# The second expert bias of a routed feed-forward tile, gathered and weighed on GpSimd instead of multiplied in on TensorE

### Which function is being tuned?

```python
def _L0_ffn_ref(x, Wg, W1, b1, W2, b2):        # D = 1024, H = 2048, 8 experts
    probs = jax.nn.softmax(xm @ Wg, axis=-1)
    topk_p, topk_i = jax.lax.top_k(probs, 2)
    ...
    for e in range(E):
        h = jax.nn.relu(xs @ W1[e] + b1[e])
        ye = h @ W2[e] + b2[e]
        y = y + (e_sorted == e)[:, None] * ye
    y = y * p_sorted[:, None]
    out = zeros.at[tok_idx].add(y)

x = x + attn_a(_layernorm(x)); x = x + _L0_ffn_ref(_layernorm(x), ...)
x = x + attn_b(_layernorm(x)); x = x + _L0_ffn_ref(_layernorm(x), ...)
```

### What was edited?

The one-hot products on TensorE are gone, and with them `b2_s`, `oh8` and the semaphore that guarded their load; layer 2 starts its banks with its own first product. For each tile GpSimd issues one more indirect DMA (`offset`), which fills a 128x1024 float32 buffer `pb2` with the expert's bias row, the same row in every partition, and GpSimd multiplies the buffer by the token's probability in place (`weigh`). There is one such buffer. The next tile's row is requested behind this tile's scatter, which waits for its eviction. ScalarE no longer evicts layer 2; VectorE does both banks with a multiply and add (`scalar_tensor_tensor`). `tcj` and `tck` move into a part of `mix` to make room.

```diff
-        b2_s = sb("b2_s", (8, D), BF16)
+        pb2 = sb("b2w", (128, D), F32)
...
@@ TensorE, layer2(k)
                     if n > 0:
-                        pe.wait_ge(S["yevA"], n)
                         pe.wait_ge(S["yevV"], n)
-                    if k == 0:
-                        pe.wait_ge(S["ldb2"], 16 * (g + 1))
-                    for m in range(2):
-                        pe.matmul(pb[4 + m][:, :], oh8[0:8, j:j + 1].broadcast_to([8, 128]),
-                                  b2_s[0:8, m * 512:(m + 1) * 512], start=True, stop=False)
...
-                                              start=False, stop=(p == 1 and c == 7))
+                                              start=(p == 0 and c == 0), stop=(p == 1 and c == 7))
@@ ScalarE
-                def yout(k):
-                    ...
-                    act.activation(ysb[k % NY][:, 0:512], pb[4][:, :], AF.Copy,
-                                   scale=pcol[:, j:j + 1]).then_inc(S["yevA"], 1)
...
-                    if k > 0:
-                        yout(k - 1)
-                yout(NTI - 1)
@@ VectorE, routing
+                if g == 0:
+                    v.wait_ge(S["oz"], 16)
...
-                v.tensor_scalar(oh8[0:8, 0:NTI], te[0:8, 0:NTI], ioc_s[0:8, 0:1], None, ALU.is_equal)
...
+                v.tensor_copy(eidx[:, 0:NTI], te[:, 0:NTI])
@@ VectorE, yout(k)
-                    v.tensor_scalar(ysb[k % NY][:, 512:1024], pb[5][:, :], pcol[:, j:j + 1], None,
-                                    ALU.mult).then_inc(S["yevV"], 1)
+                    v.wait_ge(S["yb"], n + 1)
+                    for m in range(2):
+                        ms = slice(512 * m, 512 * (m + 1))
+                        i = v.scalar_tensor_tensor(ysb[k % NY][:, ms], pb[4 + m][:, :], pcol[:, j:j + 1], pb2[:, ms],
+                                                   ALU.mult, ALU.add)
+                    i.then_inc(S["yevV"], 1)
@@ GpSimd
+                def offset(k):
+                    j = tile_of(k)
+                    pool.indirect_dma_start(
+                        out=pb2[:, :], out_offset=None, in_=b2_d,
+                        in_offset=IndirectOffsetOnAxis(ap=eidx[:, j:j + 1], axis=0),
+                        bounds_check=bc_r, oob_is_err=False).then_inc(S["gr"], 16)
+
+                def weigh(k):
+                    j = tile_of(k)
+                    pool.wait_ge(S["gr"], 16 * (NTI * g + k + 1))
+                    pool.tensor_scalar(pb2[:, :], pb2[:, :], pcol[:, j:j + 1], None, ALU.mult).then_inc(S["yb"], 1)
...
+                offset(0)
+                weigh(0)
...
                         pool.wait_ge(S["hmm"], 4 * n + 4)
                         if nx < NTI:
                             weights(nx, 1, 1)
+                        if k >= 2:
+                            weigh(k - 1)
                         if k >= 1 and k + 3 < NTI:
                             bias(k + 3)
                         if k + NX < NTI:
                             tokens(k + NX)
+                    else:
+                        weigh(NTI - 1)
...
                             weights(nx, 2, 1)
-                        pool.wait_ge(S["yevA"], n)
                         pool.wait_ge(S["yevV"], n)
                         scatter(k - 1)
+                        if k < NTI:
+                            offset(k)
```

More of the change, by code:

```diff
@@ L126, in build_nc @@
         cmp, sam = [sb(f"gm{i}", (128, 64), F32) for i in range(2)]
-        tcj, tck = [sb(f"gj{i}", (128, NTI * 8), F32) for i in range(2)]
         te, tsame, wb, wf = [sb(f"gt{i}", (128, 40), F32) for i in range(4)]
-        widx, bidx, xidx, yidx = [sb(f"ix{i}", (128, 40), U32) for i in range(4)]
-        oh8 = sb("oh8", (8, 40), BF16)
+        widx, bidx, xidx, yidx, eidx = [sb(f"ix{i}", (128, 40), U32) for i in range(5)]
         posf, sj, sr, plo, pp, pq = [sb(f"gp{i}", (128, 2 * NT), F32) for i in range(6)]
@@ L153, in build_nc @@
         sE = mix[:, 11 * D + 6240:11 * D + 7488]
+        tcj, tck = sE[:, 0:16 * NTI].bitcast(F32), sE[:, 16 * NTI:32 * NTI].bitcast(F32)
         gz, gex, gpr, goh1, goh2, geq, gtm, gcum = [mix[:, 5 * D + 256 * i:5 * D + 256 * (i + 1)].bitcast(F32)
@@ L287, in build_nc @@
         names = (
-            *[f"lx{i}" for i in range(8)], "ldi", "ldo", "ldw", "ldcv", "ldsut", "ldg", "ldb2", "ldk", "lwv", "lwo", "pfA", "pfB",
+            *[f"lx{i}" for i in range(8)], "ldi", "ldo", "ldw", "ldcv", "ldsut", "ldg", "ldk", "lwv", "lwo", "pfA", "pfB",
             "zm", "oz", "dv", "bar",
@@ L295, in build_nc @@
             "rz", "rexp", "rmask", "rmm", "rte", "rsb", "rsm", "rix",
-            *[f"gw{l}{s}{p}" for l in (1, 2) for s in "AB" for p in (0, 1)], *[f"gb{i}" for i in range(NB)],
+            *[f"gw{l}{s}{p}" for l in (1, 2) for s in "AB" for p in (0, 1)], *[f"gb{i}" for i in range(NB)], "gr", "yb",
             *[f"xg{i}" for i in range(NX)], *[f"ys{i}" for i in range(NY)],
-            "xtp", "xte", "hmm", "hevA", "hevV", "ymm", "yevA", "yevV", "dgD", "ldk2",
+            "xtp", "xte", "hmm", "hevA", "hevV", "ymm", "yevV", "dgD", "ldk2",
             "tw", "tr", "b4w", "b4r", "b5w", "b5r", "b6w", "b6r", "b7w", "b7r",
@@ L461, in layer2 @@
                     s = "AB"[stream(k)]
-                    j = tile_of(k)
                     if n > 0:
-                        pe.wait_ge(S["yevA"], n)
                         pe.wait_ge(S["yevV"], n)
-                    if k == 0:
-                        pe.wait_ge(S["ldb2"], 16 * (g + 1))
-                    for m in range(2):
-                        pe.matmul(pb[4 + m][:, :], oh8[0:8, j:j + 1].broadcast_to([8, 128]),
-                                  b2_s[0:8, m * 512:(m + 1) * 512], start=True, stop=False)
                     pe.wait_ge(S["hevA"], 2 * n + 2)
@@ L1206, in ffn @@
                 v.wait_ge(S["dv"], d.n)
-                tcj3, tck3 = [x[:, :].rearrange("p (j e) -> p j e", e=8) for x in (tcj, tck)]
+                if g == 0:
+                    v.wait_ge(S["oz"], 16)
+                tcj3, tck3 = [x.rearrange("p (j e) -> p j e", e=8) for x in (tcj, tck)]
                 iotaJ = gcon[:, 384:696].rearrange("p (j e) -> p j e", e=8)
@@ L1216, in ffn @@
                 v.wait_ge(S["dv"], d.n)
-                v.tensor_tensor(tcj[:, :], tcj[:, :], tck[:, :], ALU.subtract)
+                v.tensor_tensor(tcj, tcj, tck, ALU.subtract)
                 v.tensor_tensor(gtm, gpos[:, :], goh1, ALU.mult)
@@ L1250, in ffn @@
                 v.wait_ge(S["dv"], d.n)
-                if g == 0:
-                    v.wait_ge(S["oz"], 16)
                 sE3 = sE.rearrange("p (s j) -> p s j", j=NTI)
@@ L1566, in _ @@
             pool.dma_start(out=cols(wg_s), in_=rows(wg_d)).then_inc(S["ldg"], 16)
-            pool.dma_start(out=b2_s[:, :], in_=b2_d).then_inc(S["ldb2"], 16)
             pool.wait_ge(S["lx3"], 16)
@@ L1572, in _ @@
             pool.reg_mov(bc_w, 1023)
+            bc_r = nc.gpsimd.alloc_register("bcr")
+            pool.reg_mov(bc_r, NE - 1)
             def early(s, layer, piece):
```

### What did one profiled run look like?

How to read it: one execution, slowest core, us unless ns; L and a number is a source line. 1 busy time by engine, 2 the same in 40 slices (tenths; PEclk the granted TensorE clock), 3 DMA queues, 4 the chain that set the end, 5 groups by cost and what they waited for, 6 DMA issues and landing times.

```text
span 2512.8 us, 53906 instructions; the slowest of 8 cores (2397.8 to 2512.8 us)
## 1 busy us (share of the span) xinstructions
PE 2037.0 (81%) x20714; PEld 1560.8 (62%) x20714; DVE 883.7 (35%) x2304; ACT 711.3 (28%) x1743; POOL 849.7 (34%) x995
## 2 busy tenths in 40 slices
PE   1318899999679628999999999986259999999886
PEld 1216677777447406888888888864146777676663
DVE  4741222222112113456556555543432222222120
ACT  3511111121111104455555555542101221121110
POOL 0023455455234111223223223222145555444431
PEclk9558999999889768999999999987579999999898
DMA  9498333335963891010110110016553333838455
GB/s 219 89 251 161 60 53 57 52 53 92 176 117 45 147 177 35 20 46 31 41 50 31 36 55 23 28 37 122 117 114 52 53 58 62 174 55 146 80 97 101
DMA packets 94872, 214.40 MB, mean 85 GB/s; under 512 B 52304, under 2 KB 53520, under 8 KB 89504
## 3 DMA queue, kind: packets, MB, share of 16 engines
q0 software_dynamic: 77808, 158.66, 36.7%
q1 hardware_dynamic: 16816, 52.29, 6.2%
HBM read 1448.79 MB, written 66.58 MB: 603 GB/s over the span
## 4 chain that ended last, share of the span: by engine, by line
PE 69%; DMA 16%; DVE 6%; issue 4%; ACT 4%; another core or an unknown queue 1%; POOL 0%; DVEq 0%; POOLq 0%; SPq 0%; ACTq 0%
PE pb L455 21%; PE pb L478 20%; PE pb L718 5%; PE pb L515 5%; DMA wB<-w2f,ix 4%; PE pb L733 3%; PE pbt L698 2%; DMA wB<-w1f,ix 2%; DMA mix<-woT 2%; DMA xn_d<-mix 2%; PE pb L469 1%; DMA wA<-w2f,ix 1%; PE pbt L438 1%; PE pb L629 1%; PE pb L616 1%
## 5 line engine op out<-in xcount | busy, mean ns | idle before, releaser
L1317 DVE TENSOR_SCALAR mix<-pb,b1c 128x128 bf16<-128x128 f32 x624 | 175.9, 344 | 516.1 <-PE pb L455 463.0
L455 PE MATMUL pb<-mix,wA 128*128 128x128 bf16 x5120 | 311.9, 225 | 38.1 <-DMA wA<-w1f,ix 24.4
L455 PEld LDWEIGHTS pb<-mix,wA 128*128 128x128 bf16 x5120 | 305.2, 101 | 50.9 <-issue 42.9
L455 PE MATMUL pb<-mix,wB 128*128 128x128 bf16 x4864 | 293.8, 224 | 48.4 <-DMA wB<-w1f,ix 36.8
L455 PEld LDWEIGHTS pb<-mix,wB 128*128 128x128 bf16 x4864 | 287.2, 100 | 61.5 <-issue 53.1
L849 ACT ACTIVATE mix<-pb,b1c 128x128 bf16<-128x128 f32 x624 | 177.9, 368 | 497.9 <-PE pb L455 482.3
L478 PE MATMUL pb<-wB,mix 128*128 128x512 bf16 x1216 | 280.5, 390 | 43.6 <-DMA wB<-w2f,ix 43.6
L478 PE MATMUL pb<-wA,mix 128*128 128x512 bf16 x1280 | 289.2, 385 | 11.8 <-DMA wA<-w2f,ix 11.8
L837 ACT ACTIVATE mix<-pb,gy 128x512 f32<-128x512 f32 x78 | 53.6, 688 | 752.1 <-PE pb L478 752.1
L1304 DVE TENSOR_SCALAR mix<-pb,gy 128x512 f32<-128x512 f32 x78 | 58.6, 751 | 569.0 <-PE pb L478 569.0
L478 PEld LDWEIGHTS pb<-wB,mix 128*128 128x128 bf16 x1216 | 118.3, 100 | 203.4 <-issue 75.9
(11 more groups left out here) (318 smaller groups left out, 2918.0 us busy)
## 6 DMA issues: line engine op xcount, KB each, us to landing
wB<-x SPq DMA_DIRECT2D x8, 1024.0 KB, 19.4
out<-wB SPq DMA_DIRECT2D x4, 2048.0 KB, 35.8
Crtile<-out SPq DMA_DIRECT2D x16, 512.0 KB, 3.6
Crr<-out SPq DMA_DIRECT2D x16, 512.0 KB, 4.9
out<-Crr SPq DMA_DIRECT2D x16, 512.0 KB, 2.6
xn_d<-mix SPq DMA_DIRECT2D x16, 256.0 KB, 2.1
xn_d<-Cx3n SPq DMA_DIRECT2D x16, 256.0 KB, 3.2
mix<-wvT POOLq DMA_DIRECT2D x1, 2048.0 KB, 28.9
```

The lines of the kernel that those rows point to most:

```text
L455: i = pe.matmul(pb[q][:, cc * 128:(cc + 1) * 128], w1[:, o:o + 128], xT[k % 2][:, c * 128:(c + 1) * 128], start=(c == 0), stop=(c == 7))
L1317: i = v.tensor_scalar(hT[k % 2][:, m * 128:(m + 1) * 128], pb[q][:, cc * 128:(cc + 1) * 128], b1c[k % NB][:, m:m + 1], 0.0, ALU.add, ALU.max)
```

### How long did it take before?

| what | value |
|---|---|
| time, median of 3 runs | 2544.14 us (2518.14 to 2548.31) |
| the profiled execution's own time, its span | 2514.56 us, 2512.8 us (core 0, the slowest) |
| spans of the eight cores | 2397.8 to 2512.8 us |
| PE busy | 2037.0 us (81%) |
| DVE, ACT, POOL busy | 883.7 us (35%), 711.3 us (28%), 849.7 us (34%) |
| DMA | 214.40 MB, software queue q0 36.7% of 16 engines |
| chain that ended last | PE 69%, DMA 16%, DVE 6%, issue 4%, ACT 4% |
| window 1780 to 2513 us (the second feed-forward stage) | PE busy 621.93 us, POOL busy 306.64 us, DMA share 0.51, granted clock 0.92 |

### What was predicted before the run?

It took TensorE's 15.14 us a tile to give way to GpSimd's 16.3 us loop; +60, +20 and under 5 us, less an allowance, made about +70 us: 2608 us, range 2530 to 2690 us.

### Faster or slower?

Slower: a run takes 8.6% more time than it did.

| what | before | changed |
|---|---|---|
| time, median of 4 runs each | 2531.14 us (2516.78 to 2548.31) | 2758.2 us (2744.58 to 2862.07) |
| ratio, 95% interval | | 1.0856 [1.0554, 1.1159] |
| span of the profiled execution, core 0 | 2512.8 us | 2742.5 us |
| cores 1, 2, 3 | 2485.6, 2403.5, 2446.4 us | 2726.4, 2608.7, 2687.3 us |
| cores 4, 5, 6, 7 | 2412.0, 2397.8, 2452.5, 2435.5 us | 2551.7, 2541.3, 2536.9, 2572.8 us |

The changed kernel is slower by 8.6%. The two medians are of all executions, while the ratio is of fast ones alone and leaves out two of the changed kernel's four (2762.07 and 2862.07 us), whose two dies ran at clocks further apart. In the profiled execution all cores lose, those of the first die 205 to 241 us, those of the second die 84 to 144 us.

The account below looks back on a forecast made before the run.

Parts of the forecast that it names:

- the loop on GpSimd: GpSimd, eviction to eviction: scatter, row issue, transfer, weighing, bias and token issues, W2 issues in series, 16.3 us against 15.14.
- the tiles at full pace: Steady tiles, some 50 of 78: GpSimd's period exceeds TensorE's by 1.2 us each, +60 us.
- the changes of expert: Where the row queues behind megabytes of weights: row, weighing and doubled eviction delay TensorE, under half charged, +20 us.
- The gain: TensorE, ahead of layer 2: removing the one-hot bias products saves at most 0.53 us in each of 78 tiles, 41 us.
- The allowance: On the whole sum: a reduction for the clock and for waits that hide some of the cost, leaving about +70 us.
- under 5 us: VectorE's eviction of the second bank and the start of each stage: together they add under 5 us.

### Why was the prediction wrong?

The prediction said 2608 us, in a range of 2530 to 2690, and slower by over 2% as likeliest. The time was 2758.2 us, slower by 8.6%. The direction held, and so did the loop on GpSimd that it named as the price. Two terms of its sum were far too small, the tiles at full pace and the changes of expert, and a second cause was put at nothing.

**Main cause: with one row buffer the row's request, its transfer and the weighing stand in series in GpSimd's program, behind the tile's other issues, and the eviction waits for the end of it.** A tile took 15.14 us before and 17.04 us with the change on core 0, the slowest, and TensorE's layer 2, which had never waited for an eviction before, now did so in 38 of 78 tiles, 171.7 us in all, of the 230 us that the core lost. With a second buffer and the row requested a tile earlier, and the same bytes, issues and weighing, core 0's period fell to 14.50 us, its waits for the row from 375.0 to 7.4 us, and it was 15 to 60 us above the kernel before on that chip. With the weighing cut to one column the median interval was 14.79 us. Either link taken out frees the steady tiles, so it is the series that costs, not the work. On the two cores that have nothing of the second cause described below, before or after, a tile took 16.8 us in the same execution, by the median interval between scatters (17.3 us on core 0); on another chip two such cores took 100 to 135 us more than in the kernel before.

The rest of core 0's loss stands in the same trace. TensorE's waits for weights of layer 1 went from 61 to 108 us and those for weights of layer 2 from 55 to 37 us. Layer 1, these waits left out, took 664 us in all instead of 624 us. The products that are gone give 41 us back. With the 171.7 us that makes some 200 of the 205 us that the two stages grew by.

**The gain was sized rightly.** The prediction gave at most 41 us for the one-hot products, 0.53 us a tile. With these alone taken out the kernel took 39 us less, and a tile 0.64 us less.

**The loop was close, its weight was not.** The prediction built 16.3 us. It had 3.5 us for the weighing (measured 2.85) and 4.4 us from the end of the request to the weighing (measured 5.8: 2458.09 - 2451.27 - 1.05). The loop came out 17.04 us in the tile read, and 16.8 us on the two cores without the second cause. It was then charged for 50 of 78 tiles at 1.2 us, +60 us. Measured on core 0: 1.74 us in each of 59 steady tiles, 103 us. The prediction took its 4.4 us from a 0.6% share of a chain of waits. That share is a single wait of 4.71 us at the start of the stage, behind several gathers, and not the time of one transfer; the row has twice the bytes and a scatter right ahead of it, and which of the two made it longer no run tells. Part of the steady loss is not the loop either: in 14 tiles of the second stage core 0's layer 1 was stretched to 8.9 to 12.8 us, and the interval was no shorter for it.

The trace names the row's issue as 1.05 us, which is the writing of the request only, for the row was there 5.8 us later; the Trainium skill, page "Perfetto Trace Analysis", section "DMA Instruction — SWDGE (GPSIMD)", says just that, that the profiler's end of such an instruction is not the end of the data movement, and these 5.8 us agree. The page "DMA: Bandwidth & Descriptors" of the Trainium skill, section "Anatomy of one DMA — SWDGE (gpsimd) path", fits 2.0 us plus bytes over 436e3 for one such transfer, which for 512 KB is an estimate of 3.2 us; the trace shows 6.8 us from the start of the request, with the scatter's 512 KB ahead of it, and does not agree for a transfer in this place.

**The changes of expert were sized at a fifth.** The prediction charged +20 us, on the ground that TensorE often waits for weights anyway. On core 0 the 13 long intervals, changes and stage starts, grew by 76 us, and four intervals right behind them, in which GpSimd had caught up before, by another 26 us: 102 us. Before the change a late scatter held up GpSimd, with four output tiles of slack ahead of TensorE; now the row that lands behind it holds up the weighing, so the eviction, and with it layer 2. The waits ahead of the weighing of over 10 us sum to 218 us, where the waits for a scatter were 101.8 us, and four waits of TensorE for an eviction there make up 92.5 us. With the weighing cut to one column they stayed, and core 0 was still 80 to 114 us slower.

**The allowance went the wrong way.** The terms of +60, +20 and under 5 us were cut to "about +70" for the clock and for waits that hide some, without a number for either, and +70 on the 2544.14 us of before is 2614 us, not 2608. The granted clock of core 0 was 0.911 before and 0.883 with the change: longer waits came with a lower clock. What that cost by itself no run shows.

**A second cause was not in the prediction at all.** On some cores, mostly those of one die, TensorE stands idle inside layer 1, with no releaser in the trace. In the profile of the changed kernel it is 140.9 us on core 1 and 155.8 us on core 3 against 25.4 and 25.4 us before, but 34.7 us on the slowest core, 0, against 23.6 us. On another chip the slowest core had 135.5 us of it, and the changed kernel was at 2811.93 us there. It is the largest difference left in the kernel with two row buffers, which still took 2612 to 2712 us where six of seven executions of the kernel before took 2474 to 2482 us: the slowest cores were then those of the second die, which had 109 to 175 us of it.

The row transfer is not needed for it: without any transfer it was 73 to 159 us. With transfers alone added to the kernel before it was 12 to 45 us. The length of the weighing is not all of it either: with the weighing cut to one column it was 69 to 97 us. A weighing alone, which nothing waits for, brought 44 to 79 us on four cores that had 16 to 28 us in a kernel with neither weighing nor products. VectorE's doubled eviction cost 6 us of time, within the spread, though two cores had 46 and 51 us of idle time with it.

In the traces the gaps begin at the third to fifth issue of a train of GpSimd's issues that runs into layer 1, most often at the scatter's. With the weighing moved so that the train ahead of the scatter is shorter, each episode lost 1.36 instead of 2.62 us of TensorE's time, but the two orders ran on different chips. That GpSimd's added work brings it is borne out in part; whether by the length of the train or by the scatter, what TensorE lacks in these gaps, and why some cores never have it, is open.

### What carries over to other kernels?

Before work is moved off the busiest engine onto a gather, write down the loop that the new buffer closes: consumer done, request, transfer, preparation, consumer, and with it everything that the issuing engine has in its program between the preparation of one turn and that of the next. If one buffer carries it, its sum is a floor for the period, however idle the engines on it look; a second buffer with the request a turn earlier took the transfer out here with the same bytes (17.04 to 14.50 us a tile on core 0). A small transfer that was issued behind the scatter and large weight pieces landed 24 us after its request, so what waits for it inherits their waits; request it ahead of them, or keep it off the path of the busiest engine. And a time is that of the slowest core: mending the loop on one core brought out another cause on others.

### What did the runs show of the hardware?

- TensorE lost time inside a run of 128x128 products to gaps with no releaser, most of them of up to 1.2 us (the longest of the changed kernel 1.2 us on one chip, 2.8 us on another), while GpSimd issued indirect DMAs 0.27 us apart. It came up to about once a tile, mostly on the cores of one die (which die differed from chip to chip; the kernel before and the changed kernel on another chip each had it on two cores of the other die as well), while other cores with the same program had none. Products of 128x512 right beside them had few: 5.2, 11.3, and 4.1 us on cores 1 to 3 of the changed kernel, against 140.9, 65.2 and 155.8 us.
- GpSimd's multiplication of 128x1024 float32 by a column took 2.85 us, that of 128x256 bfloat16 925 ns, and that of 128x1 float32 0.29 us. The two element types set aside, the three lie on one line, 0.29 us and 2.5 ns for each further element: (2851 - 294) / 1023 and (925 - 294) / 255 both give 2.5 ns.
- Row transfers of 128 x 4 KB, one a tile, cost 1.3% [1.1%, 1.6%] of the kernel before together with one output tile less, although nothing but the next request waited for them.
